# A three-layer graph network with a mixture of experts on one core: where slot tables, self rows, the carry row and own rows stand in the order of work

## The diff under test

The job `tables` on VectorE moves from two steps after the last tile of phase 0 into the step of the last tile, ahead of that tile's `ylo`, and its transposes on TensorE (`turn_slots`) move one step forward. In phase 1 the gather of self rows of tile 0 is issued after the second gather of y_rows, no longer after the third. Row 0 of the first tile's one-hot matrix becomes zero through a second column of `rowval`, and ScalarE's pass that zeroed row 0 of the gathered tile is gone with its semaphore. The self products put off from the phase before are moved out of PSUM, and in phase 2 stored, one step sooner. In the steps of pairs `sev` of an odd tile comes one step later, right behind `turn` of the next odd tile.

```diff
@@ -356,7 +355,7 @@
         node_no_i = sb("node_no_i", [NP_, NF], I32)
...
         tile128 = sb("tile128", [P, 1])
-        rowval = sb("rowval", [P, 1])
+        rowval = sb("rowval", [P, 2])
         halfpow = sb("halfpow", [P, 2])
...
@@ -691,7 +690,7 @@
                         sp.dma_start(out[bass.ds(t.t * P, rows), :], obb[0:rows, :]).then_inc(f3.prior[t.slot(2)], 16)
...
                     run_plan(T, [(2, turn_rows), (0, store_early), (5, load_self), (2, out_bias)],
-                             [(max(-3, k - 5), store_late, late_tile(k, 1)) for k in range(LATE[1])], run=1)
+                             [(max(-3, k - 6), store_late, late_tile(k, 1)) for k in range(LATE[1])], run=1)
             s = ph[3]
...
@@ -744,7 +743,8 @@
             link(pool.iota(iota_i[:, 3 * P - 1:3 * P], [[1, 1]], base=0, channel_multiplier=P))
...
             link(pool.memset(rowval[:, :], 1.0))
-            link(pool.memset(rowval[0:1, :], CARRY))
+            link(pool.memset(rowval[0:1, 0:1], CARRY))
+            link(pool.memset(rowval[0:1, 1:2], 0.0))
             link(pool.memset(halfpow[:, 0:1], 0.5))
...
@@ -869,13 +869,7 @@
                 if l < 3:
...
                     if l == 1:
-                        def by_node_late(t, by_node=by_node):
-                            if t.t == 1:
-                                by_node(Tile(0))
-                            if t.t >= 1:
-                                by_node(t)
-
-                        st.append((5, by_node_late))
+                        st.append((5, by_node))
                     run_tiles(T, st, l - 1)
...
@@ -1016,11 +1010,6 @@
                     act.wait_ge(s.tr, turned_by_pe(t + -2 if t.t >= 2 else Tile(T - 2 + t.t, t.run - 1), l))
...
 
-            def first_carry(l):
-
-                act.wait_ge(ph[l].g[0], Tile(0, l - 1).landed(GRING))
-                act.activation(G[0][0:1, :], G[0][0:1, :], ACT.Copy, scale=0.0).then_inc(ph[l].c0, 1)
-
             def turn_late(t, l):
...
@@ -1029,10 +1018,8 @@
                 act.activation(turned_rows(t, l), psT[t.slot(2)][:, :, :, :], ACT.Copy).then_inc(s.ht_late, 1)
...
             for l in (1, 2):
-                first_carry(l)
                 run_tiles(T, [(2, lambda t, l=l: hhi(t, l)), (1, lambda t, l=l: turn_late(t, l)), (0, lambda t, l=l: yhi(t, l)),
                                       (3, lambda t, l=l: carry_hi(t, l)), (3, lambda t, l=l: relu(t, l))], l - 1)
-            first_carry(3)
 
...
@@ -1445,10 +1432,15 @@
                                            WUP / (Y_LN if l == 0 else Y_H), ALU.mult, ALU.mult))
...
 
+            def tables_at_last(t):
+                if t.t == STEP_TABLES:
+                    tables()
+
             FREE_STEPS = -(-NF // NODES_A_STEP)
...
             run_plan(TN,
-                     [(-1, lambda t: sev_early(t, 0)), (2, norm0), (4, stats0), (2, lo0), (0, lambda t: ylo(t, 0))],
+                     [(-1, lambda t: sev_early(t, 0)), (2, norm0), (4, stats0), (2, lo0), (0, tables_at_last),
+                      (0, lambda t: ylo(t, 0))],
                      [(-3, weight_norm, 1), (-2, weight_scale, 1), (-2, weight_lo, 0), (0, weight_lo, 1),
...
@@ -1460,8 +1452,7 @@
                         (STEP_GATE + 9, bias2_parts, None),
...
                         (STEP_SLOTS, node_ranks, None), (STEP_SLOTS + FREE_STEPS, slots_by_node, None),
-                        (STEP_SCATTER - 1, slots_turned, None), (STEP_TABLES, slot_table_loaded, None),
-                        (STEP_TABLES + 2, tables, None)],
+                        (STEP_SCATTER - 1, slots_turned, None), (STEP_TABLES, slot_table_loaded, None)],
                      [(STEP_SLOTS, STEP_SLOTS + FREE_STEPS, free_slots)])
...
@@ -1470,7 +1461,8 @@
                 s = ph[l]
...
                 after(dve, s.agg, (t + (1 - GRING)).n)
-                dve.tensor_scalar(Sm[i][:, :], iota16[:, :], colT[:, t.t:t.t + 1], rowval[:, 0:1],
+                dve.tensor_scalar(Sm[i][:, :], iota16[:, :], colT[:, t.t:t.t + 1],
+                                  rowval[:, 1:2] if t.t == 0 else rowval[:, 0:1],
                                   ALU.is_equal, ALU.mult).then_inc(s.smat, 1)
...
@@ -1522,11 +1514,19 @@
                 def sev_late(k, l=l):
...
 
-                late_steps = [(max(-3, k - 5), sev_late, k) for k in range(LATE[l - 1])]
-                run_plan(T, [(5, lambda t, l=l: one_hot(t, l)), (1, lambda t, l=l: turn(t, l)),
+                def sev_full(t, l=l):
+                    if t.t < late_from(l):
+                        sev(t, l)
+
+                def sev_between(t, l=l):
+                    if t.t >= late_from(l):
+                        sev_early(t, l)
+
+                late_steps = [(max(-3, k - 6), sev_late, k) for k in range(LATE[l - 1])]
+                run_plan(T, [(5, lambda t, l=l: one_hot(t, l)), (1, lambda t, l=l: turn(t, l)), (-1, sev_between),
                                       (2, lambda t, l=l: hlo(t, l)), (0, lambda t, l=l: ylo(t, l)), (3, lambda t, l=l: carry_lo(t, l)),
                                       (3, lambda t, l=l: combine(t, l)), (3, lambda t, l=l: sum_squares(t, l)),
-                                      (3, lambda t, l=l: sum_floor(t, l)), (0, lambda t, l=l: sev_early(t, l))],
+                                      (3, lambda t, l=l: sum_floor(t, l)), (0, sev_full)],
                          late_steps, run=l - 1)
...
@@ -1835,7 +1835,7 @@
                      [(WSTEP(m) + 1, square_sums, m) for m in range(N_FIRST, len(NAMES))]
...
                         (STEP_SLOTS - 1, counts_before, None), (STEP_SCATTER - 2, turn_nodes, None),
-                        (STEP_TABLES + 1, turn_slots, None)])
+                        (STEP_TABLES, turn_slots, None)])
 
...
@@ -1848,9 +1848,7 @@
                 pe.wait_ge(s.g[g], t.landed(GRING))
...
 
-                if t.t == 0:
-                    pe.wait_ge(s.c0, t.run + 1)
-                else:
+                if t.t > 0:
                     pe.wait_ge(s.clo, t.n - t.run)
```

More of the change, by code:

```diff
@@ L227, in __init__ @@
         self.smat = sem("smat")
-        self.c0 = sem("c0")
         self.chi = sem("chi")
```

## The computation

```python
deg = jnp.maximum(segment_sum(ones, dst, n), 1.0)[:, None]
h = layernorm(x)
for l in range(3):
    h_neigh = segment_sum(h[src], dst, n) / deg
    rst = relu(h @ W_self[l] + h_neigh @ W_neigh[l] + b[l])
    h = rst / maximum(sqrt(sum(rst * rst, -1)), 1e-12)
x = x + h
x = x + ffn(layernorm(x))      # top 2 of 8 experts, then a layernorm
```

## Where the time went without the edit

| what | value |
|---|---|
| median of 3 runs | 2096.15 us (2093.38 to 2099.16) |
| the profiled execution | 2097.97 us |
| its span in the trace | 2096.2 us |
| PE busy | 1984.7 us (95%) |
| DVE busy | 1671.5 us (80%) |
| ACT busy | 1035.4 us (49%) |
| POOL busy | 1231.8 us (59%) |
| PE busy from 480 to 500 us, from 500 to 520 us | 15.09 us, 10.30 us |
| PE busy from 980 to 1000 us, from 1440 to 1460 us | 18.32 us, 17.57 us |

### Profiler output for the unedited kernel

One profiled execution on the slowest core, in us unless ns is written; L12 is line 12 of the kernel. 1 busy time (PEld: TensorE's weight loads), 2 busy tenths in 40 slices (PEclk: granted clock), 3 DMA queues, 4 the chain that ended last, 5 costly groups with the idle time before them and its releaser, 6 DMA issues.

```text
span 2096.2 us, 43075 instructions
## 1 busy us (share of the span) xinstructions
PE 1984.7 (95%) x14773; PEld 1098.7 (52%) x14773; DVE 1671.5 (80%) x4118; ACT 1035.4 (49%) x1880; POOL 1231.8 (59%) x1238
## 2 busy tenths in 40 slices
PE   6999899997999999999999999998899999999996
PEld 2454444443444444444444444444467777777774
DVE  7678986564777777775888888885699999999985
ACT  4444333332334434443444444553677777777752
POOL 2885116674566666664444444444568888888844
PEclk9999999998999999999999999999999999999999
DMA  6664348984788888874787887675878888788853
GB/s 208 172 168 131 121 137 134 138 135 114 186 194 198 195 195 198 195 190 149 231 251 246 251 246 232 220 222 187 222 174 180 180 188 185 177 181 180 186 91 50
DMA packets 307455, 379.28 MB, mean 181 GB/s; under 512 B 176825, under 2 KB 176999, under 8 KB 307239
## 3 DMA queue, kind: packets, MB, share of 16 engines
q1 hardware_dynamic: 246423, 211.09, 40.2%
q0 software_dynamic: 60816, 165.43, 31.7%
HBM read 175.81 MB, written 165.31 MB: 163 GB/s over the span
## 4 chain that ended last, share of the span: by engine, by line
PE 48%; DVE 21%; issue 10%; DMA 7%; ACT 7%; POOL 5%; DVEq 0%; SPq 0%; ACTq 0%; POOLq 0%
PE psY L577 21%; PE psS L577 19%; DMA w_n<-HH 5%; POOL node_info L756 4%; DVE R L1494 3%; PE psT L1798 3%; ACT RR L1006 2%; DVE raw L1657 2%; DVE raw L1692 2%; DVE st6b L1669 2%; DVE area L1682 1%; DVE HH L1589 1%; PE psY L1899 1%; PE psA L1858 1%; PE psA L1857 1%
## 5 line engine op out<-in xcount | busy, mean ns | idle before, releaser
L577 PE MATMUL psY<-w_n,HT 128*128 128x512 f16 x1884 | 438.7, 383 | 31.2 <-DVE HT L1368 21.9
L577 PE MATMUL psS<-w_s,HT 128*128 128x512 f16 x1884 | 432.2, 379 | 0.0
L577 PEld LDWEIGHTS psY<-w_n,HT 128*128 128x128 f16 x1884 | 183.1, 99 | 265.1 <-DVE HT L1368 33.2
L1006 ACT ACTIVATE RR<-R 128x512 f32<-128x512 f32 x237 | 149.5, 631 | 311.6 <-DVE R L1494 311.5
L577 PEld LDWEIGHTS psS<-w_s,HT 128*128 128x128 f16 x1884 | 180.3, 98 | 199.1
L865 POOL DMA_INDIRECT y_rows<-YB,poutT x158 | 161.1, 1020 | 197.9 <-DVE YB L1375 163.1
L1385 DVE SCALAR_TENSOR_TENSOR SB<-psS,downs,bias 128x512 f32<-128x512 f32 x237 | 177.7, 750 | 77.2 <-PE psS L577 69.6
L577 PE MATMUL psS<-w_w,raw 128*128 128x512 f16 x948 | 217.5, 379 | 0.8 <-ACT raw L1107 0.8
L1375 DVE SCALAR_TENSOR_TENSOR YB<-psY,YB 128x512 f16<-128x512 f32 x237 | 162.5, 686 | 53.3 <-ACT YB L973 52.9
L858 POOL TENSOR_TENSOR scl<-ssm,halfpow 128x1 f32<-128x1 f32 x158 | 88.6, 561 | 196.0 <-DVE ssm L1512 196.0
L1017 ACT ACTIVATE HH<-RR,scl 128x512 f16<-128x512 f32 x158 | 114.0, 722 | 150.1 <-POOL scl L858 150.1
(11 more groups left out here) (311 smaller groups left out, 4044.6 us busy)
## 6 DMA issues: line engine op xcount, KB each, us to landing
self_rows<-SB SPq DMA_DIRECT2D x236, 256.0 KB, 2.7
Sl<-self_rows SPq DMA_DIRECT2D x158, 256.0 KB, 3.7
area<-in_x_dram SPq DMA_DIRECT2D x78, 256.0 KB, 4.2
y_rows<-YB SPq DMA_DIRECT2D x78, 256.0 KB, 4.4
out_dram<-obb SPq DMA_DIRECT2D x78, 256.0 KB, 4.2
raw<-in_L_gnn_W_neigh_dram SPq DMA_DIRECT2D x12, 256.0 KB, 3.6
raw<-in_L_gnn_W_self_dram SPq DMA_DIRECT2D x12, 256.0 KB
y_rows<-YB,poutT POOLq DMA_INDIRECT x158
```

The costliest lines, as they stand in the source:

```text
L577: mm = eng.matmul(acc, lhs[:, a, c, :], w[:, bpart, c, :], start=(c == 0 and n == 0), stop=(stop and c == KC - 1 and n == 2))
L1006: act.activation(RR[i][:, :], R[i][:, :], ACT.Relu).then_inc(s.rr, 1)
```

## Timing with the edit

The edit hardly moved the run time (-0.26%).

The changed kernel takes 2091.82 us (median of 18 runs, 2089.13 to 2096.90), the kernel before 2097.60 us (18 runs, 2093.38 to 2101.76). The ratio is 0.9974, 95% interval 0.9966 to 0.9981: 5.5 us less, with an interval from 4.0 to 7.1 us (0.0026, 0.0019 and 0.0034 of 2097.6). The profiled execution, the fastest of the 18, took 2089.13 us, with a span of 2087.4 us; so the two traces lie further apart (8.8 us) than the medians.

What follows compares the result with a forecast made beforehand. TensorE was taken to set the pace in the phases' middles, a VectorE, ScalarE and GpSimd loop in the pairs. Gains of 3.7 + 0.3 + 0.7 + 1.3 = 6.0 us gave 2090.2 us, range 2083 to 2095.5.

Steps and rivals of the forecast that it cites:

- the first boundary between phases: Between phases 0 and 1: earlier tables and the earlier self rows' gather start phase 1 sooner by 3.7 us.
- the one on the zeroing: Carry row's zeroing, 1.05 us each time: 0.3 us gained in all at the second and third boundaries, none at the first.
- The term for moving put-off own rows out of PSUM one step earlier: From the second start: earlier moves out of PSUM take one operation away, 0.7 us gained.
- The step on the pairs: 22 pairs: VectorE, ScalarE and GpSimd close a 10.7 us loop without TensorE, so the apparent 15 us is not gained.
- the two rivals: Pairs, from the follow-up runs: VectorE's work sets the period (10.1 us), or TensorE does (9.8 us); no chances given.
- the last copy of phases 1 and 2: Ends of phases 1 and 2: only the last copy is gained, 0.67 us each, 1.3 us.
- a way to a slower time: End of phase 0: TensorE waits for the slot table's load, or the table job delays the last output; 2099 us.

## Looking back

### Why the prediction was right, and where its terms were not

The prediction was 2090.2 us, 6.0 us below the 2096.15 us that it started from, and the measured time is 2091.82 us, 5.5 us below the kernel before (4.0 to 7.1). Sum and direction held. Its terms did not all hold, and part of the agreement is luck.

The main cause of the outcome is the first boundary between phases. From the last y_rows output of phase 0 to the first combine of phase 1 the kernel before took 13.65 us and the changed one 9.84 us: 3.81 us of the 5.5. The prediction said 3.7 us. TensorE's transposes of the tables, now ahead of the last product, put that output off by 0.13 us, so 3.7 us are left. The gain has three parts, each shown by a run. With the tables alone moved ahead of the last output the combine came 2.55 us sooner; with the self rows' gather moved as well 3.25 us; with the zeroing of the carry row gone too, 3.81 us. The prediction's description of the first two was right: the first gather had stood behind the tables, although the store that it needs had landed 2.63 us before their end, and the combine stood behind self rows whose gather was fourth in a queue of 1.36 us a gather.

The step that failed there is the one on the zeroing. The prediction put the whole 3.7 us down to the tables and the gather, which measured 3.25 us, and counted the zeroing at the later boundaries alone, as 0.3 us. It is the other way round. With both moves made and the zeroing kept, the combine came 0.56 us later than without it: once the self rows came sooner, the first gather, zeroing, sum and carry had become the longest path (the three profiled kernels without zeroing and with both moves stand at 9.72 to 9.87 us, the one with zeroing at 10.40). Before, that path had been hidden behind the self rows. With the zeroing gone the self rows end last again, in the changed kernel by some 0.13 us: they land at 502.30 us and the carry's low part ends at 502.26, so less than the zeroing's 1.05 us could be won. At the second and third boundary the zeroing gives nothing that can be seen. From the last output to the first combine it takes 12.38 to 12.74 us and 12.40 to 12.58 us in the four kernels that zero, and 12.59 to 12.79 us and 12.39 to 12.64 us in the four that don't. At phase 2 the reason is plain in the trace: TensorE was busy with put-off own rows until 992.4 us, 0.3 us past the zeroing's end, and the carry then waited for the second gather.

The term for moving put-off own rows out of PSUM one step earlier, 0.7 us, is nothing at best. TensorE does start the last of these products about 0.8 us sooner against the first combine (1.55 us behind it in place of 2.39). But the next thing that it needs is the copy of tile 0's transposed rows, which comes 6.83 us behind the first combine in both kernels. Its wait for that copy grows from 1.54 to 2.29 us, and the output of tile 10 stands 71.13 us behind the first combine before and after. The error was to count an operation taken out of VectorE's way there as time won, where the chain to the copy didn't hold it. It can cost time instead. In the four kernels with this part of the change TensorE waits 2.29 us for that copy, and in two of them the product behind the wait took 4.45 us in place of 2.76, at a granted clock of 0.60 (mean of its stretch; 1.00 in the changed kernel), and tile 10 came at 72.81 us. In the four without, the wait is 1.54 us and the product never slow. That the longer wait brings the low clock is what these eight traces suggest; no run changed the wait alone.

The step on the pairs was right, and it was the one on which most hung. The trace of before says that TensorE waited 21.9 us in all for the copy of transposed rows, 22 times about 1.0 us, 20 of them in the pairs, and the change puts the copy 0.67 us earlier. A reader of that line alone would expect 15 us. With this part of the change alone a pair took 10.660 us in place of 10.713. Two further runs show why. With 0.86 us of TensorE's products left out of each pair the period was still 10.660 us, and TensorE waited 0.86 us longer. With VectorE's move of own rows cut from 0.74 to 0.27 us the period was 10.655 us, and VectorE waited 0.44 us for ScalarE. Neither engine's amount of work sets the pace there. What repeats is a ring of dependent steps through VectorE, GpSimd and ScalarE: combine, sum of squares, floor, power, high part, low part, output of y_rows, carry, next combine. That it is this ring was shown only so far as the two rivals fell and each wait in the trace names its neighbour on it; no step of the ring was itself shortened. The Trainium skill, page Perfetto Trace Analysis, section Optimization Strategy, says to find the gaps on the engine that bounds the kernel, to see what blocks it, and to make those dependencies start sooner. By that rule the copy is the place to act, and the trace agrees that it ended the gap; but the gap came back ahead of other matmuls, since the copy wasn't on the ring.

What the pairs do give is the last copy of phases 1 and 2, 0.67 us earlier each, predicted as 1.3 us, and 0.053 us a pair in phase 2, which was not predicted and whose cause no run shows. In phase 2 the two together are 1.36 us (180.94 to 179.58 us from the output of tile 44 to the last), and the same 1.35 us with the pairs alone. In phase 1 they are 0.79 us: from the output of tile 68 to the last the three kernels without this part take 50.49 to 50.50 us and four with it 49.71 or 49.72. The sum 3.81 - 0.13 + 1.36 + 0.79 is 5.8 us, within the measured 4.0 to 7.1. The prediction's 6.0 us was close by luck: a term that was too small, 1.3 us where the pairs gave 2.1, met two terms, 0.7 and 0.3 us, that were nothing, and at the first boundary 0.45 us too much for the two moves met the 0.56 us of the zeroing, which it had left out there.

The prediction named a way to a slower time: TensorE, whose transposes of the tables now stand ahead of the last product, has to wait for the slot table's load. In the changed kernel's trace it did not come about. The slot table had been loaded and copied by 487.8 us, and TensorE turned it at 488.91, right behind its own rows, with no wait for it; TensorE's turning of the table put off its last product by 0.13 us (ScalarE's wait for it is 4.25 us in place of 4.12), and the table job delayed the last output by less than 0.1 us (ScalarE's half ended at 492.44, VectorE's began at 492.48). But in two of the five traces with early tables it did. In the changed kernel with the own rows' moves of the pairs cut to 64 columns TensorE waited 1.75 us for the slot table, with a third of each even tile's neighbour product in the pairs left out 1.78 us, and the last output came 7.74 and 7.76 us behind the one before it, in place of 5.78. That is 1.8 to 2.0 us, most of the 2.55 us that the early tables bring, and the place where the first boundary is measured, from the last output on, does not show it. Both executions ran on a second chip, on which no other kernel was traced, so whether it belongs to that chip isn't known. That late tables would not have lost this time is argued, from the last product needing nothing of them, and not shown.

The whole times of the parts all fall short of their traces, most of them within their intervals. The two moves of the first boundary alone measured a ratio of 0.9997 (0.9986 to 1.0007), at best 2.9 us less, where their trace has 3.25 us. The tables alone measured 1.0000 for 2.55 us. The two kernels that contain the whole change and do less work besides measured 0.9989 (0.9973 to 1.0005) and 0.9990 (0.9977 to 1.0003) on the second chip, the changed kernel 0.9974 (0.9966 to 0.9981) on its own. The late slot table and the slow product at the start of phase 2 are two losses that some executions have and others don't; how much of the difference they make stays open, and so does how large the change's gain is on the second chip.

### What to carry to other kernels

A wait that the profile puts down to a copy says who came last, not what a sooner copy is worth. Follow the copy's own input and the waits of the other engines round once; if they close on themselves without the waiting engine, its gap only moves.

At a start-up between phases several chains run side by side, here tables, gathers, self rows and the carry. Take the second longest as the bound of what shortening the longest brings, and look at what then leads: an operation that was free before (the 1.05 us of zeroing) may be next.

An operation moved ahead of an engine's last work brings its own inputs with it. Ask how late they can be, and not only how late they were in one trace: here the slot table was in time in three traces and 1.8 us late in two.

When the whole time scatters by 10 us and the parts are worth 1 to 3, measure each part between two events next to it in the trace, and time only the whole. But choose the first event ahead of all that the part moves, or its cost falls outside.

### What the runs showed of the hardware

In phase 1 runs differ with TensorE's waits for transposing DMAs. Between 515 and 900 us TensorE waited for them 11.1 us in the profiled run of the kernel before, 9.5 us in the changed one, 8.9 us with the boundary moves alone and 13.8 us in the changed kernel with the tables put back, with nothing changed in that stretch; phase 1 took 476.1, 473.3, 473.2 and 479.7 us in them. Phase 3 took 637.2 to 638.0 us in all eight runs.

In phase 0 runs differ with the scatters of the slot table, which GpSimd issues three to a step between its other work, waiting for earlier ones to land. In the five runs whose last output came by 494.1 us GpSimd loaded the finished table at 481.3 to 486.0 us, and the chain of waits from 400 to 480 us has no scatter in it. In the three others (499.6, 501.4 and 502.7 us) the load went out at 490.9, 494.4 and 496.1 us, and 42, 54 and 21% of that chain are GpSimd's issues of scatters. The first of the three had no wait of TensorE for the table.

At the first boundary a gather of 128 rows of 2 KB landed 3.6 to 3.9 us after its issue (the first gather, with no gather ahead of it, 3.62 us with the boundary moves alone; self rows of tile 0 3.85 us before, 3.60 us after), and issues follow one another every 1.3 to 1.4 us. By the fit that the Trainium skill gives in DMA: Bandwidth & Descriptors, section Anatomy of one DMA, for the path from GpSimd, 2.0 us and the bytes over 436 GB/s, 256 KB would take 2.6 us, an estimate. The measured 3.60 us are a microsecond more, and the measurement decides.

TensorE's granted clock fell at the first boundary, after the engine had been busy for 0.09 us (before) and 0.31 us (after) of the stretch from 495 to 500 us, and was 0.50 from 500 to 510 us, its 1.2 GHz level, before and after. The first neighbour product of phase 1, 12 matmuls, took 4.22 us before and 4.60 us after, in place of 2.75 us. The first output of phase 1 stands 12.51 us behind the first combine in both, the second 19.19 us before and 19.57 us after; the kernel with the pairs alone, unchanged at this place, has 19.87 us, so this difference is not the change's.
